# Attention of a macaron block: state updates and reads per head in array halves, slot scores made as [slot, token]

**Trace summary.** One profiled execution on the slowest core, in us unless ns is written; L12 is line 12 of the kernel. 1 busy time (PEld: TensorE's weight loads), 2 busy tenths in 40 slices (PEclk: granted clock), 3 DMA queues, 4 the chain that ended last, 5 costly groups with the idle time before them and its releaser, 6 DMA issues. The chain is left out here.

```text
span 2232.7 us, 29878 instructions
## 1 busy us (share of the span) xinstructions
PE 2074.2 (93%) x11280; PEld 1739.2 (78%) x11280; DVE 1417.0 (63%) x2579; ACT 688.9 (31%) x1188; POOL 282.5 (13%) x243
## 2 busy tenths in 40 slices
PE   0999999969999999999999999999999569999996
PEld 0888888858888888888888888878888458888885
DVE  6665666766666665665666666665668655665666
ACT  2443444533121221212222221222223134443443
POOL 4000001031020110110110110200202230000004
PEclk9999999979999999999999999999999779999998
DMA  5332333430010000000100100100100062433336
GB/s 205 134 132 94 132 119 130 154 102 8 1 36 9 8 29 8 17 27 1 33 11 1 36 8 1 36 8 1 36 1 20 38 161 95 133 130 101 119 119 245
DMA packets 46926, 149.50 MB, mean 67 GB/s; under 512 B 5856, under 2 KB 5856, under 8 KB 46816
## 3 DMA queue, kind: packets, MB, share of 16 engines
q1 hardware_dynamic: 38544, 121.13, 16.8%
q0 software_dynamic: 8272, 26.76, 3.6%
HBM read 125.83 MB, written 22.04 MB: 66 GB/s over the span
## 5 line engine op out<-in xcount | busy, mean ns | idle before, releaser
L1154 PE MATMUL at_pj<-at_w_lo,at_xT_hi 128*128 128x512 f32 x512 | 207.1, 405 | 0.0
L1154 PE MATMUL at_pj<-at_w_hi,at_xT_hi 128*128 128x512 f32 x512 | 201.0, 392 | 0.0
L1154 PE MATMUL at_pj<-at_w_hi,at_xT_lo 128*128 128x512 f32 x512 | 200.6, 392 | 0.0
L1128 PE MATMUL at_pj<-at_xT_hi,at_w_lo 128*128 128x512 f32 x384 | 162.0, 422 | 0.8 <-DVE at_xT_lo L969 0.8
L503 DVE TENSOR_TENSOR first_ff_w_lo<-first_ff_stage,first_ff_w_hi 128x1024 fp32r<-128x1024 f32 x80 | 98.0, 1225 | 101.1 <-ACT first_ff_w_hi L365 101.1
L503 DVE TENSOR_TENSOR last_ff_w_lo<-last_ff_stage,last_ff_w_hi 128x1024 fp32r<-128x1024 f32 x80 | 97.9, 1224 | 99.4 <-ACT last_ff_w_hi L365 99.4
L1128 PE MATMUL at_pj<-at_xT_lo,at_w_hi 128*128 128x512 f32 x384 | 153.0, 398 | 0.0
L1128 PE MATMUL at_pj<-at_xT_hi,at_w_hi 128*128 128x512 f32 x384 | 152.8, 398 | 0.0
L772 POOL TENSOR_TENSOR at_coef<-at_ms,minus_half 128x4 f32<-128x4 f32 x64 | 63.6, 1010 | 590.9 <-DVE at_ms L1088 590.9
L748 POOL TENSOR_TENSOR at_w_lo<-at_stage,at_w_hi 128x1024 fp32r<-128x1024 f32 (+1 forms) x36 | 78.4, 2178 | 416.7 <-ACT at_w_hi L812 416.7
L1108 DVE TENSOR_TENSOR xres<-at_r,xres 128x512 f32<-128x512 f32 x128 | 88.1, 688 | 61.2 <-PE at_r L1307 61.2
(11 more groups left out here) (283 smaller groups left out, 4921.8 us busy)
## 6 DMA issues: line engine op xcount, KB each, us to landing
first_ff_stage<-wff SPq DMA_DIRECT2D x80, 512.0 KB, 3.2
last_ff_stage<-wff SPq DMA_DIRECT2D x80, 512.0 KB, 3.3
at_stage<-watt SPq DMA_DIRECT2D x24, 512.0 KB, 3.7
at_stage<-watt SPq DMA_DIRECT2D x16, 384.0 KB, 3.3
xres<-x SPq DMA_DIRECT2D x4, 1024.0 KB, 10.2
first_ff_xg<-sorted_rows SPq DMA_DIRECT2D x4, 1024.0 KB, 6.4
slot_rows<-first_ff_y POOLq DMA_DIRECT2D x4, 1024.0 KB, 5.4
last_ff_xg<-sorted_rows SPq DMA_DIRECT2D x4, 1024.0 KB, 7.3
```

The source lines that it names most:

```text
L1128: last = pe.matmul(PJ[(7 * k + part) % 2][:, :], wq(w, kk, part), x[:, kk, tok], start=(kk == 0 and n == 0), stop=(kk == KC - 1 and n == 2))
L1154: last = pe.matmul(PJ[(7 * k + 3 + t) % 2][:, :], x[:, kk, tok], wvg(w, kk), start=(kk == 0 and n == 0), stop=(kk == KC - 1 and n == 2))
```

**Timings so far.**

- measured, median of 3: 2237.46 us (2235.6 to 2238.39)
- span of the profiled execution: 2232.7 us
- TensorE busy: 2074.2 us (93%)
- VectorE busy: 1417.0 us (63%)
- ScalarE busy: 688.9 us (31%)
- TensorE idle at waits, 640 to 1680 us: 11.6 us in 6 waits before line 1208, 1.4 us in 7 before line 1307

**Computes.**

```python
z = jax.lax.cumlogsumexp(s, axis=2)
g = jnp.exp(jnp.concatenate([z[:, :, :1], z[:, :, :-1]], axis=2) - z)
p = jnp.exp(s - z)
...
def step_k(hk, x):
    q_t, k_t, p_t, g_t = x
    hk = hk * g_t[:, :, None, :] + k_t[..., None] * p_t[:, :, None, :]
    return (hk, jnp.einsum('bhk,bhkm->bhm', q_t, hk))
_, okT = jax.lax.scan(step_k, hk0, (qT, kT, pT, gT))
pvT = jax.nn.softmax(okT, axis=-1)
...
def step_v(hv, x):
    pv_t, v_t, p_t, g_t = x
    hv = hv * g_t[..., None] + p_t[..., None] * v_t[:, :, None, :]
    return (hv, jnp.einsum('bhm,bhmv->bhv', pv_t, hv))
_, ovT = jax.lax.scan(step_v, hv0, (pvT, vT, pT, gT))
```

**Change tried.** The scores are made as [slot, token], each head into its own half of the partitions, scaled there by 1/z (no turned copy of 1/z is made), turned to [token, slot] for the softmax, and the exponentials are turned back to [slot, token], where VectorE scales them by 1/z as it reads them out; ScalarE's read-out of that turn goes. The key and value updates compute only each head's own block, as two matmuls of 64 stationary columns each, where one of 128 computed both heads' blocks and the crossing ones. hv holds each head in its own half of the partitions. The read of hv goes over chunks outside and heads inside. The other hunks declare the buffers and semaphores.

```diff
@@ -652,10 +652,11 @@
         gate = sb("at_gate", [P, 2, UC, 2 * DV])
         en = sb("at_en", [P, UC, P])
         kn = sb("at_kn", [P, UC, P])
-        rz = sb("at_rz", [P, UC, P])
+        rzT = sb("at_rzT", [P, UNIT])
         am = sb("at_am", [P, 2, UC, P])
         hk = sb("at_hk", [P, UC, P])
-        hv = sb("at_hv", [P, UC, 2 * DV])
+        hv = sb("at_hv", [P, UC, DV])
+        okT = sb("at_okT", [P, UNIT])
         ok = sb("at_ok", [P, UC, P])
         pv = sb("at_pv", [P, UC, P])
         pT = sb("at_pT", [P, UNIT])
...
@@ -867,8 +868,6 @@
                     if more:
                         e_exp(i, k + 1)
                         vg_read(i, k + 1, 0)
-                    act.wait_ge(p_tr, count(i, k, 1, 0))
-                    act.activation(pT[:, :], R[3][:, :], ACT.Copy).then_inc(p_out, 1)
                     if more:
                         vg_read(i, k + 1, 1)
                     if last and k > 0:
...
@@ -1006,8 +1005,8 @@
                 for k in range(UNITS):
                     more = not last_pair or k < UNITS - 1
                     first = k % HALVES == 0
-                    dve.wait_ge(z_tr, count(i, k, 1, 0))
-                    dve.reciprocal(rz[:, :, :], R[2][:, :].rearrange("p (a b) -> p a b", a=UC)).then_inc(rz_done, 1)
+                    dve.wait_ge(z_done, count(i, k, 1, 1))
+                    dve.reciprocal(rzT[:, :], zT[:, :]).then_inc(rz_done, 1)
                     dve.wait_ge(dk_mm, count(i, k, 1, 0))
                     for cc in range(UC if first else UC - 1):
@@ -1031,18 +1030,20 @@
                     dve.wait_ge(ok_mm, count(i, k, 1, 0))
                     dve.wait_ge(rz_done, count(i, k, 1, 1))
-                    dve.tensor_tensor(ok[:, :, :], R[2][:, :].rearrange("p (a b) -> p a b", a=UC), rz[:, :, :], ALU.mult).then_inc(ok_scaled, 1)
-                    dve.wait_ge(ok_scaled, count(i, k, 1, 1))
-                    by_head = lambda x: x[:, :, :].rearrange("p a (h m) -> p (a h) m", h=2)
+                    dve.tensor_tensor(okT[:, :], R[2][:, :], rzT[:, :], ALU.mult).then_inc(ok_scaled, 1)
+                    by_head = lambda x: x.rearrange("p a (h m) -> p (a h) m", h=2)
+                    turned_ok = R[5][:, :].rearrange("p (a b) -> p a b", a=UC)
                     spread = lambda x: x[:, :].rearrange("p (a b) -> p a b", b=1).to_broadcast([P, 2 * UC, M])
-                    dve.tensor_reduce(highest[:, :], by_head(ok), op=ALU.max, axis=AX.X).then_inc(highest_done, 1)
+                    dve.wait_ge(ok_tr, count(i, k, 1, 0))
+                    dve.tensor_reduce(highest[:, :], by_head(turned_ok), op=ALU.max, axis=AX.X).then_inc(highest_done, 1)
                     dve.wait_ge(highest_done, count(i, k, 1, 1))
-                    dve.tensor_tensor(by_head(ok), by_head(ok), spread(highest), ALU.subtract).then_inc(ok_shifted, 1)
+                    dve.tensor_tensor(by_head(ok[:, :, :]), by_head(turned_ok), spread(highest), ALU.subtract).then_inc(ok_shifted, 1)
+                    if more:
+                        s_clip(i, k + 1)
                     dve.wait_ge(pv_done, count(i, k, 1, 1))
-                    dve.tensor_tensor(ok[:, :, :], pv[:, :, :], rz[:, :, :], ALU.mult).then_inc(pz_done, 1)
-                    if more:
-                        s_clip(i, k + 1)
                     dve.tensor_reduce(den[:, :], pv[:, :, :].rearrange("p a (h m) -> p h a m", h=2), op=ALU.add, axis=AX.X).then_inc(den_done, 1)
+                    dve.wait_ge(p_tr, count(i, k, 1, 0))
+                    dve.tensor_tensor(pT[:, :], R[3][:, :], rzT[:, :], ALU.mult).then_inc(p_out, 1)
                     if more:
                         gate_make(i, k + 1, 0)
                     dve.wait_ge(den_done, count(i, k, 1, 1))
@@ -1056,11 +1057,10 @@
                         dve.tensor_tensor(am[:, b, :, :],
                                           R[4 + b][:, :].rearrange("p (a t) -> p a t", a=4),
                                           c["causal"][:, :].rearrange("p (a t) -> p a t", a=1).to_broadcast([P, 4, P]), ALU.mult).then_inc(b_masked, 1)
+                    dve.wait_ge(dv_mm, count(i, k, 1, 0))
                     for cc in range(UC if first else UC - 1):
                         to = (cc + 1) % UC
-                        if cc % 2 == 0:
-                            dve.wait_ge(dv_mm, count(i, k, 2, cc // 2))
-                        part = R[2 + cc // 2][:, (cc % 2) * 2 * DV:(cc % 2 + 1) * 2 * DV]
+                        part = R[2][:, cc * DV:(cc + 1) * DV]
                         if first and cc == 0:
                             last = dve.tensor_copy(hv[:, to, :], part)
                         else:
@@ -1202,11 +1202,6 @@
                     first = k % HALVES == 0
                     b2 = k % 2
-                    pe.wait_ge(z_done, count(i, k, 1, 1))
-                    pe.wait_ge(u_lo, count(i, k, 2, 0))
-                    for cc in range(UC):
-                        last = pe.transpose(R[2][:, chunk(cc)], zT[:, chunk(cc)], c["ident"][:])
-                    last.then_inc(z_tr, 1)
                     if k == UNITS - 1 and more:
                         pe.wait_ge(piece_lo, i * NP + 1 + 7)
                     if more:
@@ -1216,7 +1211,9 @@
                     pe.wait_ge(kn_out, count(i, k, 1, 1))
                     pe.wait_ge(added, count(i, k, UC, 0))
                     for cc in range(UC if first else UC - 1):
-                        last = pe.matmul(R[5][:, chunk(cc)], kn[:, cc, :], en[:, cc, :], start=True, stop=True)
+                        for h in range(2):
+                            last = pe.matmul(R[5][half(h), cc * P + 64 * h:cc * P + 64 * h + 64], kn[:, cc, half(h)], en[:, cc, half(h)],
+                                             start=True, stop=True)
                     last.then_inc(dk_mm, 1)
                     pe.wait_ge(q_out, count(i, k, 1, 1))
@@ -1228,26 +1225,29 @@
                     if more:
                         project_k(i, k + 1)
-                    pe.wait_ge(rz_done, count(i, k, 1, 1))
-                    pe.wait_ge(hk_done, i * HK_AT[UNITS] + HK_AT[k + 1] + 1)
+                    pe.wait_ge(u_lo, count(i, k, 2, 0))
                     pe.wait_ge(a_masked, count(i, k, 2, 2))
                     for cc in range(UC):
-                        state = not (first and cc == 0)
-                        if state:
-                            pe.matmul(R[2][:, chunk(cc)], qT[:, b2, chunk(cc)], hk[:, cc, :], start=True, stop=False, skip_group_check=True)
                         for h in range(2):
-                            last = pe.matmul(R[2][:, cc * P + 64 * h:cc * P + 64 * h + 64], am[:, h, cc, :], en[:, cc, half(h)],
-                                             start=not state, stop=True, skip_group_check=True)
+                            last = pe.matmul(R[2][half(h), chunk(cc)], en[:, cc, half(h)], am[:, h, cc, :],
+                                             start=(cc == 0), stop=(first and cc == 0), skip_group_check=True)
+                    pe.wait_ge(hk_done, i * HK_AT[UNITS] + HK_AT[k + 1] + 1)
+                    for cc in range(1 if first else 0, UC):
+                        last = pe.matmul(R[2][:, chunk(cc)], hk[:, cc, :], qT[:, b2, chunk(cc)], start=False, stop=True, skip_group_check=True)
                     last.then_inc(ok_mm, 1)
                     if more:
                         project_s(i, k + 1)
+                    pe.wait_ge(ok_scaled, count(i, k, 1, 1))
+                    for cc in range(UC):
+                        last = pe.transpose(R[5][:, chunk(cc)], okT[:, chunk(cc)], c["ident"][:])
+                    last.then_inc(ok_tr, 1)
                     if k == UNITS - 1 and more:
                         pe.wait_ge(piece_lo, i * NP + 1 + 9)
                     if more:
                         project_vg(i, k + 1, 0)
-                    pe.wait_ge(pz_done, count(i, k, 1, 1))
+                    pe.wait_ge(pv_done, count(i, k, 1, 1))
                     for cc in range(UC):
-                        last = pe.transpose(R[3][:, chunk(cc)], ok[:, cc, :], c["ident"][:])
+                        last = pe.transpose(R[3][:, chunk(cc)], pv[:, cc, :], c["ident"][:])
                     last.then_inc(p_tr, 1)
                     if more:
                         project_vg(i, k + 1, 1)
@@ -1260,11 +1260,11 @@
                                 last.then_inc(b_mm, 1)
                     pe.wait_ge(v_out, count(i, k, UC, UC))
-                    for b in range(2):
-                        for a in range(2 if first or b == 0 else 1):
-                            cc = 2 * b + a
-                            last = pe.matmul(R[2 + b][:, a * 2 * DV:(a + 1) * 2 * DV], en[:, cc, :], v[:, b2, cc, :], start=True, stop=True)
-                        last.then_inc(dv_mm, 1)
+                    for cc in range(UC if first else UC - 1):
+                        for h in range(2):
```

(44 more changed lines are left out.)

**Predicted.** TensorE was taken as the bound in the attention. Block savings of about 1.5 us a unit, less 0.3 for shape changes and 0.2 to 0.3 for waits, net about 1 us times 32, some 31 us: 2206 us, range 2184 to 2252.

**Outcome.** The edit saved 2.4% of the run time.

The changed kernel takes 2183.78 us (2182.22 to 2185.81, 4 runs) against 2237.67 us before (2235.6 to 2238.39, 4 runs). The ratio is 0.9763 with a 95% interval of 0.9749 to 0.9777: 53.9 us or 2.4% faster.

The account below looks back on a forecast made before the run.

Parts of the forecast that it names:

- TensorE is the bound, and only start-to-start times of its small blocks count: Attention stage: TensorE slices at nine tenths or more, 13 us idle over about a thousand; small f32 blocks' start-to-start time counts.
- Column halves overlap as row halves do: Value update: 16 matmuls of 128 columns in two column halves take about 1.1 us if overlapping, 1.95 us if not.
- Alternating the halves in the hv read saves 0.4 us a unit: Read of hv: 12 instructions at 100 ns each, one half after the other; alternating saves about 0.4 us a unit.
- The value update saves 0.7 us: Value update: from 1.83 us to about 1.1 us with overlapping column halves, counted as 0.7 us a unit.
- The scores save 0.25 us: Slot scores: from 2.37 us to 2.1 us, as 16 paired instructions (1.1 us) and 8 full ones (1.0 us).
- The key update saves 0.2 us: Key update: from 0.98 us to about 0.8 us, counted as 0.2 us a unit.
- Changes of the array's shape give back 0.3 us: TensorE: extra changes of the array's shape may cost 0.3 us, set against the savings of about 1.5 us.
- Waits cost 0.2 to 0.3 us a unit: Mask chain behind VectorE's reciprocal and the normalisation lose slack as TensorE gets faster: 0.2 to 0.3 us a unit.
- The net, 1 us times 32: Whole attention: net saving of about 1 us in each of 32 units, some 31 us; chance of faster 0.69.
- The way to the other side: Column halves do not overlap: scores, key and value updates lose, +0.7 us a unit, about 2258 us; chance of slower 0.24.

**Why the prediction was right in direction and too small in size.**

The main cause of the measured 53.9 us is that neighbouring matmuls in different halves of the array overlap: one that follows a matmul in the other half starts sooner after it. With the two heads put one after the other in all four blocks of the table below, and everything else of the change kept, the kernel took 2230.82 us instead of 2183.78 us, 47 us more; that everything else is worth 7.5 us net, as the kernel before took 2238.35 us beside it. With only the column halves put one after the other it took 2221.0 us, 37 us more, and with only the row halves 2199.24 us, 15 us more. Whether the loads of the stationary operands or the multiplications overlap, these times do not separate.

The time per unit (512 tokens of a pair of heads, 32 in all), from starts of blocks in the timelines, averaged over units that start a sequence and units that do not (us):

| block | before | all halves in turn | as changed | forecast saving | measured saving |
|---|---|---|---|---|---|
| key update | 0.87 | 0.78 | 0.56 | 0.2 | 0.31 |
| slot scores | 2.48 | 2.31 | 1.83 | 0.25 | 0.65 |
| value update | 1.62 | 1.29 | 0.94 | 0.7 | 0.68 |
| hv read | 1.42 | 1.42 | 0.98 | 0.4 | 0.44 |
| sum | 6.39 | 5.80 | 4.31 | 1.55 | 2.08 |
| whole unit | 38.76 | 38.50 | 36.96 | 1.0 | 1.80 |

The score block before, in a unit that continues a sequence, begins and ends so; from its start to that of the projection behind it are 2.59 us:

```profile
956.89 0.38 PE L1237 MATMUL at_r<-at_hk,at_qT 128*128 128x128 f32 x2
...
957.50 0.44 PE L1237 MATMUL at_r<-at_hk,at_qT 128*128 128x128 f32 x2
957.78 0.56 PE L1239 MATMUL at_r<-at_en,at_am 128*128 128x64 f32 x4
...
959.48 0.48 PE L1128 MATMUL at_pj<-at_xT_hi,at_w_lo 128*128 128x512 f32 x1
```

- **TensorE is the bound, and only start-to-start times of its small blocks count.** Right. It stayed at nine tenths or more through the attention but for its end, and the unit shrank by 1.80 us where the four blocks shrank by 2.08 us.
- **Column halves overlap as row halves do.** Right. 16 instructions of 128 columns take 1.02 us alternating and 1.51 us one half after the other. The Trainium skill, in TensorEngine Tiling (Array Packing), section Tiling Modes, says that different tiles can load weights and multiply in parallel; these two numbers agree, with a factor of 1.48.
- **Alternating the halves in the hv read saves 0.4 us a unit.** Right: 0.44 us, and it returned in full when only that order was undone. As the two heads also write to two output buffers there, the alternation of buffers was not tried apart from that of the halves.
- **The value update saves 0.7 us.** Right on average, 0.68 us, in part by luck: the forecast priced the four chunks of a unit that starts a sequence, which saved 0.81 us, and the other kind has three and saved 0.56 us.
- **The scores save 0.25 us.** This was the largest miss: 0.65 us. The forecast set the 24 instructions of a unit that continues a sequence against the 2.37 us of a unit that starts one, which has 22; the right counterpart took 2.59 us. It also priced the half-width instructions at 69 ns and the full ones at 125 ns; they take 64 and 115 ns. What made the full ones faster than the 140 ns that they took before, where they alternated with matmuls of 64 moving columns, was not tried by itself.
- **The key update saves 0.2 us.** Too little: 0.31 us. The 64-column instructions take 39 ns each when they alternate.
- **Changes of the array's shape give back 0.3 us.** Near in size, but only in part what it was booked for: 2.08 less 1.80 is 0.28 us. Of it 0.10 us lies in the unchanged full-height block behind the value update (1.88 before, 1.98 us after) and 0.09 us in the projection ahead of the half-width scores (2.90 and 2.99 us), both beside a new change of shape. Another 0.08 us lies in the projection behind the new turn of the scores (2.77 and 2.85 us), which the forecast booked as no change. With the score block's two shapes mixed, which makes five more changes a unit on average, the kernel took 2212.95 us, 0.18 us a change; with three more a unit, it took 37.48 us on average instead of 36.96 us, 0.17 us a change. Had the change mixed them, over half of its gain would be gone.
- **Waits cost 0.2 to 0.3 us a unit.** Wrong. Between 640 and 1640 us TensorE waited for other engines for 3.0 us, against 1.2 us before, so this term is under 0.1 us a unit: the waits for the masks and for the normalised rows, which the forecast had in mind, were 0.2 and 1.5 us in all. That the turn of the scores, the two VectorE passes and the exponential fit under one projection was forecast and held, with about 0.5 us to spare.
- **The net, 1 us times 32.** The sum of the blocks was short by about 0.5 us, most of it in the scores, and the waits were put about 0.2 us too high: 1.80 us a unit instead of 1. The last two units, where there is less work left to fill TensorE, did not shorten in the traces (77.8 us together before, 79.6 us after), which the forecast had left out. The forecast was 2206 us; the measured 2183.78 us is 0.2 us below the low end of its range, 2184.
- **The way to the other side: without overlap 0.7 us a unit slower, 2258 us.** Wrong as well as not what happened. It took 122 ns for a half-width matmul that does not overlap, the time of a full one (by the length of a merged row; from start to start that one took 117 ns). It takes 94 ns with 128 columns and 56 ns with 64, so the kernel with the halves of all four blocks one after the other is not slower than the one before: 2230.82 against 2238.35 us.

**What to carry to other kernels.**

Where TensorE is full, look for matmuls that use half of its rows or columns and order them so that each follows one in the other half: here this order alone is worth 47 us of 2231, with no instruction added or removed. Keep matmuls of one shape together, as each change of shape costs about as much as two or three of the small instructions. Price a block by the row of the same kind of unit, and check whether work around it fills the time of a longer chain before charging a wait to it.

**What the runs showed of the hardware that was not expected.**

- An f32 instruction with 64 stationary columns is faster than one with 128 even with the halves one after the other: 94 against 115 to 124 ns for 128 moving columns, and 56 ns for 64.
- Overlap of two halves falls short of a factor of two. For column halves it is 94 to 64 ns (1.48), for row halves 16 instructions in 1.64 us to 1.09 us (1.50).
- A change between half-width and full matmuls costs 0.17 to 0.18 us, whether or not a matmul adds to sums just written. The Trainium skill, in TensorEngine Tiling (Array Packing), section Tiling Modes, says that a change of tiling mode drains the engine; the two kernels with mixed shapes agree with it so far as the cost follows the number of changes, 0.52 us for three and 0.88 us for five; no row shows the draining itself.
